# Third layer of a graph network: gathered rows multiplied by the identity into the open edge term, with two term banks

## The chip, the cores and the metric

The kernel runs on one core of one Trainium2 chip. The time is that of one execution on the device in microseconds (us), of the one core that it uses. Its engines are TensorE (PE in the profile, its weight loads PEld), VectorE (DVE), ScalarE (ACT), GpSimd (POOL) and SyncE (SP), each with its own instruction stream; they wait for each other through semaphores, and the DMA queues move data beside them. Work goes through SBUF (the engines' memory) and PSUM (eight banks of 128 x 512 fp32 in which TensorE accumulates).

## The reference

Four graph layers over 6250 nodes of 128 features and 106,250 edges (all four use the same list of edges, sorted by destination). The change is in the third layer, a GATv2 attention with eight heads of 16 features:

```python
xl = (x @ W_l + b_l).reshape(-1, H, O)
xr = (x @ W_r + b_r).reshape(-1, H, O)
ee = (edge_attr @ W_e).reshape(-1, H, O)
m = jax.nn.leaky_relu(xl[src] + xr[dst] + ee, NEG_SLOPE)
logits = jnp.einsum('eho,ho->eh', m, att)
lmax = jax.ops.segment_max(logits, dst, num_segments=N)
exl = jnp.exp(logits - lmax[dst])
denom = jax.ops.segment_sum(exl, dst, num_segments=N)
alpha = exl / (denom[dst] + 1e-16)
msg = xl[src] * alpha[:, :, None]
out = jax.ops.segment_sum(msg, dst, num_segments=N)
```

What the change touches is the sum `xl[src] + xr[dst] + ee` that goes into the leaky relu. All data is fp32.

## The kernel before, in words

The program runs phases one after the other, with a barrier between them: setup, a norm, the edge phase of the first layer, its MLP, a norm, the edge phase of the second layer, its node part, the edge phase of the third layer (`soft_sweep` with layer 2, called by `edge_phase`, from about 2560 to 3680 us of the span), its feed-forward part, and two more sweeps of the same function (layers 3 and 4, the two attention convolutions of the fourth layer). In those two, `full` is false, and none of the changed lines does any work except the list of semaphore names.

The sweep takes the edges in 208 groups of 512 (four blocks of 128). Each engine has a `step(t)` that is written out by hand; `sweep16` unrolls the first 16 steps, runs 12 rounds of a loop of 16 steps, and adds the last ones. A step works on group t in its first part and on older groups in the others: logits of t - 1, maxima and exponentials in batches of four groups, message, scatter and flip of group t - 7 (`LAG`), addition to the sums of t - 8.

What each engine does in the third layer, with lines of the profile:

- GpSimd: four indirect gathers a group (L1254), 128 rows of `xl` each, into one of 16 slots of `rows`. From group 16 on it waits for the message of the group 16 back.
- SP: loads the group's edge attributes, the one-hot of destinations and a window of 64 destination rows (`load_first`), four groups ahead, after the semaphore `edge_term` of the group four back; further loads for the scan and the scatter.
- TensorE, `edge_terms(g)`: it waits for the gather, transposes the four gathered blocks into `rows_bank` (L1327) and signals `rows_T`; then it waits for `z` of the group before, and for the loads, and puts the attributes times `W_e` (L1333) and the destination rows times the one-hot (L1334) into `term_bank`, an accumulation of two matmuls, and signals `edge_term`. Then come the scatter of group t - 7 (four fp32 matmuls, L1368), the logits of group t - 1 (L1341), and the flip of the window (L1375, L1376). Once in four groups there are small matmuls for the maxima and factors (L1385, L1401, L1408, L1414, L1415).
- ScalarE: copies the transposed rows from `rows_bank` into `z`, in SBUF (L1289); the window copy (L1294), the weight columns (L1284), the exponentials (L1298).
- VectorE: the leaky step of group t - 1 in place in `z` (L1518); the addition to the sums (L1454 to L1462); the message multiply (L1509); scans for the maxima (L1471, L1477); and, last in the step but for `carry_on`, the addition of `term_bank` to `z` (L1537), which signals `z`.

`wait_past` is a wait for a count of a semaphore, `settle` an empty instruction that holds the waits ahead of it, `piece(b)` the b-th 128 columns. The other layers use L1352 and L1358 (`dst_logits`, `src_logits`), where a block of columns is multiplied by the identity in an open accumulation.

Of the kernel before, what the change touches and what calls it, by code (L numbers as in the profile page):

```python
# [21 lines left out]
ALU = mybir.AluOpType  # L22
ACT = mybir.ActivationFunctionType
# [8 lines left out]
TPG = 4  # L32
# [17 lines left out]
AROUND = 16  # L50
# [22 lines left out]
def settle(eng):  # L73

    eng.nop(nofuse=True)
# [139 lines left out]
def wait_past(eng, sem, at, n, add):  # L215

    v = at.times(n, add)
    if at.i is not None or v > 0:
        eng.wait_ge(sem, v)
# [225 lines left out]
def piece(b):  # L445
    return slice(b * P, (b + 1) * P)
# [667 lines left out]
def soft_sweep(nc, io, sb, layer):  # L1114
# [3 lines left out]
    full = layer == 2  # L1118
# [6 lines left out]
    phase = f"soft{layer}"  # L1125
    FIRST = AROUND if full else 4 * AROUND
    LAST = G + LAG if full else STEPS * (NCH - 1 + BEHIND) + 14
    names = ("order cleared starts_in cont_in rows_T rows_out edge_term z leaky src_out logits lanes_out running backward fend carry_psum carry shift init_psum init maxima "
             "shifted factor_log weights_lane factor spread weights_T weights_out factor_psum factor_out columns message "
             "scattered window_copied window_T").split()  # L1130
    s = sems(nc, phase, *names, gathered=AROUND, attr=AHEAD, dst_rows=DST, onehotT=4, onehot=4)

    with ExitStack() as ctx:
# [3 lines left out]
        rows = tile("rows", [P, AROUND, TPG, width])  # L1137
# [23 lines left out]
            src_cols = tile("src_cols", [P, TPG, L])  # L1161
            dst_cols = tile("dst_cols", [2 * W, BATCH // 2, L])

        term_bank = sb.psum[:, 0, :]
        rows_bank = sb.psum[:, 1, :]
        lane_bank = [sb.psum[0:L, 2 if full else k, :] for k in range(2)]
        weights_bank = [sb.psum[:, 3 + k, 0:TPG * L] for k in range(2)]
        window_bank = sb.psum[0:W, 5, 0:D + H]
# [15 lines left out]
        def side(g):  # L1184
            return slice(g.slot(2) * W, g.slot(2) * W + W)

        def pair(g):
            return g.slot(8) // 2

        with nc.Block() as block:  # L1190
# [66 lines left out]
            @block.scalar  # L1257
            def _(act):
                def take_sources(g):

                    for j in range(BATCH):
                        x = At(g.i, g.base + j, AROUND)
                        act.wait_ge(s.gathered[x.slot(AROUND)], x.uses(AROUND, 16 * TPG))
                    if g.back(BATCH).exists():
                        act.wait_ge(s.logits, g.back(BATCH).uses(BATCH))
                    first = g.slot(AROUND)
                    settle(act)
                    act.activation(src_cols.rearrange("p t (h j) -> p t h j", j=BATCH),
                                   rows[:, first:first + BATCH, :, D:D + H].rearrange("p j t h -> p t h j"), ACT.Copy).then_inc(s.src_out, 1)

                def step(t):
                    if not full and t.back(BATCH).closes(0):
                        take_sources(t.back(BATCH))
                    g = t.back(BATCH + 3)
                    if g.closes(0):
                        q = g.half()
                        act.wait_ge(s.weights_T, g.uses(BATCH))
                        act.activation(weights[:, q].rearrange("p t l -> p (t l)"), weights_bank[q], ACT.Copy).then_inc(s.weights_out, 1)
                    g = t.back(LAG)
                    if g.exists():  # L1280
                        act.wait_ge(s.weights_out, g.uses(BATCH))
                        wait_past(act, s.scattered, g, 1, -1)
                        j = g.slot(BATCH)
                        act.activation(message[:, g.slot(2), :, D:D + H], weights[:, g.half(), :, j::BATCH], ACT.Copy).then_inc(s.columns, 1)  # L1284
                    g = t
                    if g.exists() and full:
                        act.wait_ge(s.rows_T, g.times(1, 1))
                        wait_past(act, s.logits, g, 1, -1)
                        act.activation(z[:, g.slot(2)], rows_bank, ACT.Copy).then_inc(s.rows_out, 1)  # L1289
                    g = t.back(LAG)  # L1290
                    if g.exists():
                        act.wait_ge(s.scattered, g.times(1, 1))
                        wait_past(act, s.window_T, g, 1, 0)
                        act.activation(window, window_bank, ACT.Copy).then_inc(s.window_copied, 1)  # L1294
                    g = t.back(BATCH + 2)
                    if g.closes(0):
                        act.wait_ge(s.shifted, g.uses(BATCH))
                        act.activation(lanes, lanes, ACT.Exp).then_inc(s.weights_lane, 1)  # L1298
                        act.wait_ge(s.factor_log, g.uses(BATCH))
                        act.activation(factor, growth, ACT.Exp).then_inc(s.factor, 1)  # L1300
                        act.wait_ge(s.factor, g.uses(BATCH))
                        if g.back(BATCH).exists():
                            act.wait_ge(s.factor_psum, g.back(BATCH).uses(BATCH))
                        act.activation(factors, mask, ACT.Copy, scale=factor).then_inc(s.spread, 1)
                    g = t.back(BATCH)
                    if g.closes(0):
                        act.wait_ge(s.logits, g.times(1, BATCH) if full else g.uses(BATCH))
                        if g.back(BATCH).exists():
                            act.wait_ge(s.weights_T, g.back(BATCH).uses(BATCH))
                        act.activation(lanes, lane_bank[g.half()], ACT.Copy).then_inc(s.lanes_out, 1)  # L1310

                    if nodes:
                        if chunk_of(t, 0) is not None:
                            added(act, t)
                        nodes.act_steps(act, t)

                sweep16(nc, act, LAST, step, FIRST)

            @block.tensor
            def _(pe):  # L1320
                def edge_terms(g):
                    k = g.slot(AHEAD)
                    pe.wait_ge(s.gathered[g.slot(AROUND)], g.uses(AROUND, 16 * TPG))
                    wait_past(pe, s.rows_out, g, 1, 0)
                    settle(pe)
                    for b in range(TPG):
                        last = pe.transpose(rows_bank[:, piece(b)], rows[:, g.slot(AROUND), b, :], sb.ident)  # L1327
                    last.then_inc(s.rows_T, 1)
                    wait_past(pe, s.z, g, 1, 0)
                    pe.wait_ge(s.attr[k], g.uses(AHEAD, 16))  # L1330
                    pe.wait_ge(s.dst_rows[k], g.uses(AHEAD, 16))
                    pe.wait_ge(s.onehotT[pair(g)], g.uses(8, 16))
                    pe.matmul(term_bank, sb.L2_We, attrs[:, k], start=True, stop=False)  # L1333
                    pe.matmul(term_bank, dst_rows[side(g), k], onehotT[side(g), pair(g)], start=False, stop=True).then_inc(s.edge_term, 1)  # L1334

                def head_logits(g):
                    j = g.slot(BATCH)
# [85 lines left out]
            def _(v):  # L1423
# [90 lines left out]
                def step(t):  # L1514
                    g = t.back(1)
                    if g.exists() and full:
                        v.wait_ge(s.z, g.times(1, 1))
                        v.scalar_tensor_tensor(z[:, g.slot(2)], z[:, g.slot(2)], 0.2, z[:, g.slot(2)], ALU.mult, ALU.max).then_inc(s.leaky, 1)  # L1518
                    g = t.back(LAG)
                    if g.closes(0):  # L1520
                        q = g.half()
                        v.wait_ge(s.factor_psum, g.uses(BATCH))
                        v.tensor_copy(factor_of[:, q], factor_bank).then_inc(s.factor_out, 1)
                        v.tensor_copy(factor_head[:, q], factor_head_bank).then_inc(s.factor_out, 1)
                    if t.back(LAG + 1).exists():
                        add(t, t.back(LAG + 1))
                    if g.exists():
                        weigh(g)
                    if t.back(BATCH + 1).closes(0):
                        running_max(t.back(BATCH + 1))  # L1530
                    if t.back(BATCH + 2).closes(0):
                        shift_lanes(t.back(BATCH + 2))
                    g = t
                    if g.exists() and full:
                        v.wait_ge(s.edge_term, g.times(1, 1))
                        v.wait_ge(s.rows_out, g.times(1, 1))
                        v.tensor_tensor(z[:, g.slot(2)], term_bank, z[:, g.slot(2)], ALU.add).then_inc(s.z, 1)  # L1537
                    if t.back(BATCH + 1).closes(0):
                        carry_on(t.back(BATCH + 1))

                    if nodes:
                        nodes.dve_steps(v, t)
# [788 lines left out]
```

## Time and profile before

| | us |
|---|---|
| median of 3 runs | 6269.65 (6258.03 to 6273.49) |
| the profiled execution, its own time | 6277.17 |
| its span, first to last instruction | 6275.4 |
| TensorE busy in it | 4602.7 |
| VectorE busy | 2651.8 |
| ScalarE busy | 1468.7 |
| GpSimd busy | 4040.7 |

A busy share is a mean over phases with different limits, so it is read by stretch. Ends of matmuls are modelled and overlap with the next one's start; costs on TensorE are read from start to start. The granted clock is that of TensorE, as a share of full speed (1.00 is 2.4 GHz, 0.50 is 1.2 GHz).

### The profile page before, as it was taken

How to read it: one execution, taken by the hardware profiler on the slowest of the kernel's cores; microseconds unless marked ns; L12 is line 12 of the kernel's file. 1: busy time of each engine (PE TensorE's matmuls, PEld its weight loads, DVE VectorE, ACT ScalarE, POOL GpSimd, SP SyncE). 2: the span in 40 equal slices, each digit the busy share in tenths (PEclk: the TensorE clock that was granted, in tenths of full speed). 3: DMA queues.
4: the chain of work that ended last, by engine and by line, in shares of the span. 5: the costliest groups of instructions: out<-in, count | busy, mean ns of one | idle time of the engine just before them, and what ended most of it. 6: DMA issues, size and time to landing. Idle time of an engine off the chain costs nothing. (4 is left out here: it accounts for less than half of the span.)

```text
span 6275.4 us, 89837 instructions
## 1 busy us (share of the span) xinstructions
PE 4602.7 (73%) x20063; PEld 2911.6 (46%) x20063; DVE 2651.8 (42%) x8097; ACT 1468.7 (23%) x4157; POOL 4040.7 (64%) x4164
## 2 busy tenths in 40 slices
PE   3888888546666666799999978567677756776776
PEld 2666666334444444344444445344344433433443
DVE  3222222320000003577777755455555544555555
ACT  2111111321111113222222236312222211212221
POOL 2777777257777760577777710377777747777775
PEclk9999999855555557899999977566766656667666
DMA  4333333144444431455555510245554534444443
GB/s 123 104 105 104 104 104 105 39 138 105 105 106 105 106 91 30 124 165 164 165 164 165 164 40 14 54 106 110 109 110 108 109 68 107 106 107 107 106 106 76
DMA packets 561841, 663.39 MB, mean 106 GB/s; under 512 B 196749, under 2 KB 392718, under 8 KB 560767
## 3 DMA queue, kind: packets, MB, share of 16 engines
q1 hardware_dynamic: 428479, 385.53, 20.6%
q0 software_dynamic: 133120, 275.45, 19.8%
q14 instruction: 190, 1.56, 0.1%
q8 instruction: 52, 0.85, 0.1%
HBM read 580.89 MB, written 86.45 MB: 106 GB/s over the span
## 5 line engine op out<-in xcount | busy, mean ns | idle before, releaser
L1254 POOL DMA_INDIRECT soft_rows<-table,sources x2496 | 2460.5, 986 | 1422.0 <-issue 1417.4
L1368 PE MATMUL psum<-soft_message,soft_onehot 128*64 128x136 f32 (+2 forms) x4992 | 939.0, 348 | 386.2 <-ACT soft_message L1284 193.1
L1368 PEld LDWEIGHTS psum<-soft_message,soft_onehot 128*64 128x64 f32 x4992 | 743.0, 175 | 818.1 <-issue 586.5
L678 POOL DMA_INDIRECT edges1n_rows<-table,sources x832 | 786.2, 945 | 405.5 <-issue 405.1
L678 POOL DMA_INDIRECT edges0n_rows<-table,sources x832 | 793.8, 954 | 354.0 <-issue 354.0
L1294 ACT ACTIVATE soft_window<-psum 64x136 f32<-64x136 f32 (+2 forms) x624 | 171.5, 275 | 1874.6 <-PE psum L1368 1873.4
L807 PE MATMUL psum<-L_We,edges0n_attrs 64*128 64x128 f32 x1664 | 430.2, 437 | 199.9 <-DVE edges0n_term L918 193.4
L791 PE MATMUL psum<-edges1n_rows,edges1n_onehot 128*64 128x129 f32 x1664 | 399.0, 419 | 204.3 <-DMA edges1n_rows<-table,sources 204.2
L891 DVE TENSOR_TENSOR sums<-sums,psum 128x64 f32 x416 | 90.2, 217 | 999.9 <-PE psum L824 945.2
L807 PEld LDWEIGHTS psum<-L_We,edges0n_attrs 64*128 64x128 f32 x1664 | 369.7, 324 | 282.2 <-DVE edges0n_term L918 182.0
L1460 DVE TENSOR_TENSOR sums<-sums,psum 128x64 f32 x624 | 136.6, 219 | 778.0 <-PE psum L1376 771.8
L918 DVE TENSOR_TENSOR edges0n_term<-psum,edges0n_rows 128x512 f32<-128x512 f32 x208 | 143.8, 691 | 748.9 <-issue 506.9
L791 PEld LDWEIGHTS psum<-edges1n_rows,edges1n_onehot 128*64 128x64 f32 x1664 | 321.1, 219 | 290.8 <-issue 223.7
L1509 DVE TENSOR_TENSOR soft_message<-soft_rows,psum 128x512 f32<-128x512 f32 x624 | 417.8, 670 | 0.2 <-issue 0.2
L791 PE MATMUL psum<-edges0n_message,edges0n_onehot 128*64 128x128 f32 x1664 | 409.1, 428 | 0.0
L1352 PE MATMUL psum<-soft_onehotT,soft_dst_cols 128*16 128x512 f32 (+1 forms) x416 | 322.1, 869 | 54.7 <-DMA soft_dst_cols<-adst 54.7
L791 PEld LDWEIGHTS psum<-edges0n_message,edges0n_onehot 128*64 128x64 f32 x1664 | 325.7, 223 | 43.6 <-issue 40.3
L708 ACT ACTIVATE edges0n_message<-edges0n_term 128x512 f32<-128x512 f32 x208 | 131.0, 630 | 891.2 <-DVE edges0n_term L918 887.7
L1375 PEld LDWEIGHTS psum<-ident,soft_window 64*128 64x128 f32 x624 | 94.9, 152 | 464.3 <-issue 464.3
L1375 PE MATMUL psum<-ident,soft_window 64*128 64x64 f32 x624 | 183.2, 294 | 159.0 <-ACT soft_window L1294 158.4
L774 PE MATMUL psum<-ident,edges1n_onehot 128*64 128x128 f32 x832 | 214.8, 412 | 41.0 <-DMA edges1n_onehot<-onehots 32.1
L1334 PE MATMUL psum<-soft_onehotT,soft_dst_rows 64*128 64x512 f32 x416 | 235.6, 646 | 0.0
(243 smaller groups left out, 6563.8 us busy)
## 6 DMA issues: line engine op xcount, KB each, us to landing
soft_onehotT<-onehotsT SPq DMA_DIRECT2D x312, 256.0 KB
soft_onehot<-onehots SPq DMA_DIRECT2D x624, 128.0 KB, 2.1
soft_attrs<-in_ea128T SPq DMA_DIRECT2D x208, 256.0 KB, 3.1
soft_rows<-table,sources POOLq DMA_INDIRECT x2496
edges0n_attrs<-in_ea64T SPq DMA_DIRECT2D x208, 128.0 KB, 2.6
onehots<-edges0n_onehot SPq DMA_DIRECT2D x208, 128.0 KB, 1.7
edges1n_onehot<-onehots SPq DMA_DIRECT2D x208, 128.0 KB
onehotsT<-edges1n_flat SPq DMA_DIRECT2D x208, 128.0 KB, 2.5
```

Source lines behind the costliest of these rows:

```text
L678: pool.indirect_dma_start(rows[:, k, t, :], None, table, bass.IndirectOffsetOnAxis(sb.sources[:, g * TPG + t:g * TPG + t + 1], 0)).then_in ...
L774: last = pe.transpose(onehotT_bank[:, piece(k)], onehot[:, g.slot(8), k], sb.ident)
L791: last = pe.matmul(window_bank[:, 0 if narrow else k, :], onehot[:, g.slot(8), k], what, start=not narrow or k == 0, stop=not narrow or k ...
L807: last = pe.matmul(out, attrs[:, g.slot(AHEAD), piece(k)], sb.L0_We if layer == 0 else sb.L2_We, start=True, stop=not soft)
L918: v.tensor_tensor(term[:, g.slot(2)], term_bank[g.slot(2)].rearrange("p (t n) -> p t n", t=TPG), rows[:, g.slot(8)], ALU.add).then_inc(s.t ...
L1254: pool.indirect_dma_start(rows[:, k, t, :], None, table[0:NCH * CN], bass.IndirectOffsetOnAxis(sb.sources[:, g * TPG + t:g * TPG + t + 1], ...
L1294: act.activation(window, window_bank, ACT.Copy).then_inc(s.window_copied, 1)
L1334: pe.matmul(term_bank, dst_rows[side(g), k], onehotT[side(g), pair(g)], start=False, stop=True).then_inc(s.edge_term, 1)
L1352: pe.matmul(lane_bank[g.half()], dst_cols[:, j // 2], onehotT[:, pair(g)], start=j == 1, stop=False).then_inc(s.edge_term, 2)
L1368: last = pe.matmul(window_bank, onehot[:, k, b], message[:, g.slot(2), b, :], start=b == 0, stop=b == TPG - 1)
L1375: pe.transpose(window_T[:, 0:W], window[:, 0:D], sb.ident[0:W, 0:W])
L1509: v.tensor_tensor(message[:, g.slot(2), :, 0:D].rearrange("p t (h c) -> p t h c", h=H), rows[:, g.slot(AROUND), :, 0:D].rearrange("p t (h ...
```

## The change

Each group's sum `xl[src] + xr[dst] + ee` is now made wholly in PSUM. TensorE puts the attribute and the destination terms into a bank first; then it waits for the gather and multiplies each gathered block by the identity into the same open accumulation, where before it was transposed into a bank of its own. Two term banks take turns in place of one term bank and one rows bank, so TensorE waits for the `z` of two groups back. ScalarE copies the finished sum into `z` and signals `z`; VectorE's addition is gone, and its leaky step waits for ScalarE. The semaphores `rows_T` and `rows_out` are gone.

```diff
-        term_bank = sb.psum[:, 0, :]
-        rows_bank = sb.psum[:, 1, :]
+        term_bank = [sb.psum[:, k, :] for k in range(2)]
...
                     if g.exists() and full:
-                        act.wait_ge(s.rows_T, g.times(1, 1))
+                        act.wait_ge(s.edge_term, g.times(1, 1))
                         wait_past(act, s.logits, g, 1, -1)
-                        act.activation(z[:, g.slot(2)], rows_bank, ACT.Copy).then_inc(s.rows_out, 1)
+                        act.activation(z[:, g.slot(2)], term_bank[g.slot(2)], ACT.Copy).then_inc(s.z, 1)
...
                 def edge_terms(g):
                     k = g.slot(AHEAD)
-                    pe.wait_ge(s.gathered[g.slot(AROUND)], g.uses(AROUND, 16 * TPG))
-                    wait_past(pe, s.rows_out, g, 1, 0)
-                    settle(pe)
-                    for b in range(TPG):
-                        last = pe.transpose(rows_bank[:, piece(b)], rows[:, g.slot(AROUND), b, :], sb.ident)
-                    last.then_inc(s.rows_T, 1)
-                    wait_past(pe, s.z, g, 1, 0)
+                    bank = term_bank[g.slot(2)]
+                    wait_past(pe, s.z, g, 1, -1)
                     pe.wait_ge(s.attr[k], g.uses(AHEAD, 16))
                     pe.wait_ge(s.dst_rows[k], g.uses(AHEAD, 16))
                     pe.wait_ge(s.onehotT[pair(g)], g.uses(8, 16))
-                    pe.matmul(term_bank, sb.L2_We, attrs[:, k], start=True, stop=False)
-                    pe.matmul(term_bank, dst_rows[side(g), k], onehotT[side(g), pair(g)], start=False, stop=True).then_inc(s.edge_term, 1)
+                    settle(pe)
+                    pe.matmul(bank, sb.L2_We, attrs[:, k], start=True, stop=False)
+                    pe.matmul(bank, dst_rows[side(g), k], onehotT[side(g), pair(g)], start=False, stop=False)
+                    pe.wait_ge(s.gathered[g.slot(AROUND)], g.uses(AROUND, 16 * TPG))
+                    settle(pe)
+                    for b in range(TPG):
+                        last = pe.matmul(bank[:, piece(b)], rows[:, g.slot(AROUND), b, :], sb.ident, start=False, stop=b == TPG - 1)
+                    last.then_inc(s.edge_term, 1)
...
-                    g = t
-                    if g.exists() and full:
-                        v.wait_ge(s.edge_term, g.times(1, 1))
-                        v.wait_ge(s.rows_out, g.times(1, 1))
-                        v.tensor_tensor(z[:, g.slot(2)], term_bank, z[:, g.slot(2)], ALU.add).then_inc(s.z, 1)
```

## Rows read from the trace of the kernel before

**Rows 1.** The page's first line.

```profile
span 6275.4 us, 89837 instructions
```

**Rows 2.** Busy time by stretch: length, busy time by engine, clock, DMA share, GB/s.

```profile
2600.00:2605.00 5.00, 5.00 (x8) 0.86 (x6) 1.68 (x5) 1.53 (x3) 3.78 (x5) 0.50 0.32 83
...
2611.00:3629.00 1018.00, 995.13 (x4478) 464.41 (x4476) 727.92 (x1947) 297.14 (x826) 776.32 (x793) 1.00 0.57 165
```

**Rows 3.** TensorE in order of time, one group: start, duration, what it is.

```profile
3049.76 0.66 PE L1327 MATMUL psum<-ident,soft_rows 128*128 128x128 f32 x4
3050.25 1.02 PE L1333 MATMUL psum<-soft_attrs,L_We 128*128 128x512 f32 x2
3051.21 1.12 PE L1334 MATMUL psum<-soft_onehotT,soft_dst_rows 64*128 64x512 f32 x2
3052.26 1.14 PE L1368 MATMUL psum<-soft_message,soft_onehot 128*64 128x136 f32 x8
3053.33 1.04 PE L1341 MATMUL psum<-soft_z,att 128*32 128x512 f32 x2
...
3054.56 0.66 PE L1327 MATMUL psum<-ident,soft_rows 128*128 128x128 f32 x4
```

**Rows 4.** Waits of TensorE, 2611 to 3660 us: total us, times, longest.

```profile
PE psum L1368 <- DVE soft_message L1509: 14.3, 12, 1.3
PE psum L1408 <- ACT soft_lanes L1298: 9.0, 50, 0.2
```

**Rows 5.** TensorE in order of time: one round of 16 groups, its waiting starts.

```profile
2907.10 1.11 PE L1368 MATMUL psum<-soft_message,soft_onehot 128*64 128x136 f32 x8 [1.07 <-DVE soft_message L1509]
...
2919.52 0.40 PE L1408 MATMUL psum<-ident,soft_lanes 32*128 32x32 f32 x4 [0.19 <-ACT soft_lanes L1298]
...
2940.08 0.40 PE L1408 MATMUL psum<-ident,soft_lanes 32*128 32x32 f32 x4 [0.18 <-ACT soft_lanes L1298]
...
2990.59 1.11 PE L1368 MATMUL psum<-soft_message,soft_onehot 128*64 128x136 f32 x8 [1.19 <-DVE soft_message L1509]
```

**Rows 6.** VectorE in order of time, at a turn of the loop.

```profile
2984.63 0.69 DVE L1537 TENSOR_TENSOR soft_z<-psum,soft_z 128x512 f32<-128x512 f32 x1 [1.04 <-PE psum L1334]
2987.72 0.69 DVE L1518 SCALAR_TENSOR_TENSOR soft_z<-soft_z 128x512 f32<-128x512 f32 x1 [2.39 <-issue]
...
2989.76 0.69 DVE L1509 TENSOR_TENSOR soft_message<-soft_rows,psum 128x512 f32<-128x512 f32 x1
```

**Rows 7.** GpSimd in order of time: a gather, the sixteenth after it, the last.

```profile
2911.30 1.11 POOL L1254 DMA_INDIRECT soft_rows<-table,sources  x1 [0.30 <-issue]
...
2931.74 1.24 POOL L1254 DMA_INDIRECT soft_rows<-table,sources  x1 [0.31 <-issue]
...
3628.96 0.94 POOL L1254 DMA_INDIRECT soft_rows<-table,sources  x1 [0.30 <-issue]
```

**Rows 8.** TensorE in order of time: transposes of group 6 and of the last group.

```profile
2598.90 0.63 PE L1327 MATMUL psum<-ident,soft_rows 128*128 128x128 f32 x4 [2.21 <-DMA soft_rows<-table,sources]
...
3653.11 0.66 PE L1327 MATMUL psum<-ident,soft_rows 128*128 128x128 f32 x4
```

**Rows 9.** One line, L1358, in layers 3 and 4: count, min/median/max ns.

```profile
L1358 PE MATMUL psum<-ident,soft_src_cols x832: 272/418/421, 4032.0 to 6229.8; 128*16 128x128 f32 x84, 128*4 128x128 f32 x83
```

**Rows 10.** TensorE in order of time, second layer's node part, at clock 1.00.

```profile
2405.50 0.49 PE L1786 MATMUL psum<-L_W,layer_h_in 128*128 128x128 f32 x2
2405.82 0.39 PE L1787 MATMUL psum<-L_W,layer_sum_in 128*128 128x128 f32 x2
2406.05 0.39 PE L1788 MATMUL psum<-L_W,layer_h_in 128*128 128x128 f32 x2
```

**Rows 11.** Groups by line, 2560 to 3680 us: count, busy us, mean ns, idle before.

```profile
L1518 DVE SCALAR_TENSOR_TENSOR soft_z<-soft_z 128x512 f32<-128x512 f32 x208 | 142.8, 686 | 31.4 <-issue 26.4
L1537 DVE TENSOR_TENSOR soft_z<-psum,soft_z 128x512 f32<-128x512 f32 x208 | 140.6, 676 | 122.9 <-PE psum L1334 122.9
L1289 ACT ACTIVATE soft_z<-psum 128x512 f32<-128x512 f32 x208 | 124.3, 597 | 219.6 <-PE psum L1327 214.4
```

More of the change, by code:

```diff
@@ L1127, in soft_sweep @@
     LAST = G + LAG if full else STEPS * (NCH - 1 + BEHIND) + 14
-    names = ("order cleared starts_in cont_in rows_T rows_out edge_term z leaky src_out logits lanes_out running backward fend carry_psum carry shift init_psum init maxima "
+    names = ("order cleared starts_in cont_in edge_term z leaky src_out logits lanes_out running backward fend carry_psum carry shift init_psum init maxima "
              "shifted factor_log weights_lane factor spread weights_T weights_out factor_psum factor_out columns message "
```

## The prediction

> **What bounds the kernel now.** The change touches one stage, the sweep of the third layer, so I look for that stage's limit and not the program's. The span is 6275.4 us [rows 1]; the profiled execution took 6277.17 us, 7.5 us over the median of the three runs (6269.65 us). I make the sum against the profiled execution and add the same difference to the median.
>
> First the busy time by stretch: from 2611 to 3629 us TensorE is busy for 995.13 of 1018.00 us, 97.8%, at a granted clock of 1.00, its upper level (2.4 GHz), while VectorE has 727.92 us, ScalarE 297.14 and GpSimd 776.32 [rows 2]. That names TensorE, but a busy share can hide slack, so the second view is TensorE in order of time over one plain group [rows 3]. Read the start times, not the durations (ends overlap): transposes at 3049.76, attribute matmul 3050.25, destination matmul 3051.21, scatter 3052.26, logits 3053.33 (the flip of the window follows them), and the next transposes at 3054.56. That is 4.80 us with no gap.
>
> Third, the waits of TensorE from 2611 to 3660 us: 14.3 us in 12 times on VectorE's message, 9.0 us in 50 times on the exponentials, nothing else [rows 4]. The 12 waits come once a round of the 16-group loop: scatters that waited start at 2907.10 and 2990.59, 83.49 us apart, while the plain beat of four groups is 20.56 us (2919.52 to 2940.08) [rows 5]; four beats make 82.24 us, and the waiting adds 1.25. Its cause stands in VectorE's timeline: the addition into z at 2984.63, then 2.39 us of idle "issue" before the leaky step at 2987.72 (its loop turns over), so the message multiply starts only at 2989.76 and the scatter waits [rows 6].
>
> Fourth, GpSimd, the only near rival. Sixteen gathers take 20.44 us (2911.30 to 2931.74) [rows 7], almost TensorE's beat of 20.56. At group 6 TensorE waited 2.21 us for its rows (2598.90); the last group's transposes start at 3653.11 [rows 8], 24 us after the last gather was issued at 3628.96 [rows 7]. TensorE therefore falls slowly behind the gathers: **TensorE is the bound from group 7 on, GpSimd close under it.** Whatever is added to TensorE goes to the end; what is taken away is soon capped by the gathers.
>
> **The change, part by part.**
>
> *Removed on TensorE:* four transposes a group, from 3049.76 to 3050.25: 0.49 us [rows 3].
>
> *Added on TensorE:* four matmuls with the 128 gathered edges as weights and the identity as the moving 128 columns, accumulating. The kernel already multiplies by the identity in this way at L1358: 832 instructions for 4 matmuls x 52 batches x 2 layers, so two instructions to an fp32 matmul [rows 9], where a transpose is one [rows 3]. So four become eight. No row has this exact shape in this stage. The scatter, eight instructions with 64-column weights and 136 moving columns, takes 1.07 us from its start to the next (3052.26 to 3053.33) [rows 3]; scaled to 128 columns 1.01 us. With full 128-column weights at the upper clock there are L1787 to L1788, 0.23 us a matmul (2405.82 to 2406.05), and L1786 to L1787, 0.32 us [rows 10]. Four of them: 0.92 us at the least, 1.28 us at the most. I take 1.03 us, nearest to the scatter, which is the same run of eight in the same stage, with a little for the wider weights. The net is 1.03 - 0.49 = **0.54 us a group** (bounds 0.43 and 0.79). The Trainium skill ("TensorE: Matmul & The Clock Gate", section Terms) says that transpose mode is four times faster for FP32; by that the part would be 4 x 0.49 = 1.96 us. The rows speak for twice, not four times; it stands as a rival below.
>
> From group 7 to 207 are 201 groups: 201 x 0.54 = **+108.5 us** (86 to 159).
>
> *Order and waits on TensorE.* Edge and destination terms now go ahead of the wait for the gather. In the steady part that wait is over long before, so the move costs nothing there; the cover is the gathers' lead, which grows (were it gone, the gathers' beat of 20.44 us would set the pace, which is no slower than today's). In the first seven groups there is no scatter and TensorE waits for gathers anyway, so the longer identity part is hidden in those waits, and the two long matmuls now run inside them. After the wait at 2598.90 the clock stands at 0.50, the lower level, from 2600 to 2605 us [rows 2]. About 2 us of matmuls (3050.25 to 3052.26 in the plain group, [rows 3]) move into the wait and some of the slow stretch may go: I take -4 us (0 to -8). The extra settling step may cost nothing measurable; the step to the scatter has the same kind of wait and is in the 4.80 us.
>
> *Removed on VectorE:* the addition into z, 208 x 0.676 us [rows 11], 141 us of an engine with slack. It matters at one place: it is the last step ahead of the loop's turnover. Without it the 2.39 us begin right after the preceding message multiply, while TensorE is in the group's edge terms, and those are 0.54 us longer too. The message should come over 1 us earlier; TensorE's waits at the turn are 1.3 us at the longest. I take all 14.3 us back: **-14 us** (0 to -14). The 50 waits on the exponentials stay: their chain (start of the shift, VectorE, ScalarE) and TensorE's work beside it are not changed.
>
> *ScalarE:* it still makes one 128x512 copy a group, but of the finished sum, so it starts after the last identity matmul instead of after the transposes. Its wait has the columns and the window copy around it: the window copy waits for the scatter, which ends over 1 us later, so nothing behind is held. VectorE's leaky step then waits for ScalarE. The logits that need it come one step later, behind a whole edge part and a scatter (over 4 us), while copy (0.60 us) and leaky step (0.69 us) take about 1.3 us [rows 11]: hidden, and were it not, TensorE would lose that part of 1.3 us a group that is bare. With two term banks TensorE waits for the copy of two groups back: never.
>
> *Queues:* SP's loads wait for the edge term four groups back and have three groups of lead. GpSimd waits for the message 16 groups back; being faster now than TensorE, it will stop there in the second half, some nine groups ahead of need, at no cost.
>
> Sum: 108.5 - 14 - 4 = **+90 us** on the profiled execution, 6367 us; on the median 6269.65 + 90 = **6360 us**.
>
> **The rivals.** 0.3% (19 us) is about what a measurement of this kernel can tell from no change.
>
> A. *The identity part costs no more than the transposes did.* The point from which the sign turns is (14 + 4) / 201 = 0.09 us a group. Then the turn's waits and the start are all that is left, -14.3 - 8 = -22 us, 6248 us, and the gathers' 20.44 us a beat allow no more. For it: the same data and the same identity, and the smaller load on VectorE. Against: two instructions a matmul at L1358, eight starts in the scatter. Chance 0.04. A landing within 19 us either way, through a half-sized cost: 0.04.
>
> B. *Weight loads are exposed at each matmul* (L1786's 0.32 us is the pattern, [rows 10]): 201 x 0.79 - 18 = +141 us, 6411 us. For it: consecutive weights differ in each of the four matmuls, and with full width. Against: the transposes load full weights too and start every 0.12 us. Chance 0.15.
>
> C. *The turnover wait stays*, since the leaky step now hangs on ScalarE's copy: +104 us, 6374 us. This lies inside my range; chance 0.15.
>
> D. *An identity matmul in full fp32 takes four times a transpose,* each of its partial products streamed by itself: four times 0.49 us, net 1.47 us a group, 201 x 1.47 - 18 = +277 us, 6547 us. For it: the transposes are the only fp32 work here with one instruction to a block, so something is left out in them. Against: it makes 0.49 us a matmul, and the dearest row has 0.32 [rows 10]. The rule of the Trainium skill's page above is the one that would give this; no row here bears it out. Chance 0.03.
>
> E. *The change does nothing*, were TensorE's rows only modelled and the gathers the real pace: then GpSimd would have to wait for nothing and TensorE to wait for gathers, but after 2611 us it waits for none [rows 4]. It is within the 0.04 of no change.
>
> **How the numbers follow.** My forecast (net 0.43 to 0.65, with the turn's waits gone) has 0.59, C 0.15, B 0.15, D 0.03, no change 0.04, A 0.04. Cheapest end: 201 x 0.43 - 14 - 8 = +64, and 6 us for the spread of runs: 6328. Dear end: B's 6411 with some spread: 6420. Slower by over 0.3%: 0.92; within: 0.04; faster: 0.04.
>
> **What would show it.** In the profile after: eight instructions a group on the identity line, spanning about 1.03 us; the beat of four groups 20.56 + 2.16 = 22.7 us, and a round of 16 near 90.9 us instead of 83.5; no waits of the scatter on VectorE's message at the turns; VectorE some 141 us less busy; GpSimd with new waits on the message in the second half; clock still 1.00; every other stage unchanged. I am wrong if the beat stays at 20.6 (A, E), if it exceeds 23.7 (B, D), or if TensorE shows new waits on ScalarE or VectorE.

## The result and the profile after

The changed kernel takes 6403.74 us (median of 8 runs, 6395.46 to 6408.35) against 6273.82 us of the kernel before (8 runs, 6258.03 to 6288.39): ratio 1.0205, 95% interval 1.0192 to 1.0219, **about 130 us slower**. The prediction was +90 us, 6360 us, with a range to 6420 us.

The page of the changed kernel, its first lines (busy time, share, instructions):

```profile
span 6407.6 us, 91111 instructions
...
PE 4764.9 (74%) x20895; PEld 3039.4 (47%) x20895; DVE 2516.6 (39%) x7889; ACT 1468.2 (23%) x4157; POOL 4093.7 (64%) x4164
```

The span is 132.2 us longer than in [rows 1]. Busy time by stretch, columns as in [rows 2]:

```profile
2600.00:2605.00 5.00, 3.44 (x16) 1.50 (x15) 2.35 (x6) 0.60 (x1) 3.82 (x4) 1.00 0.52 138
...
2611.00:3750.00 1139.00, 1127.89 (x5261) 576.63 (x5260) 601.30 (x1746) 296.99 (x827) 829.95 (x800) 1.00 0.49 147
```

TensorE is busy for 1127.89 of 1139.00 us, 99.0%, at clock 1.00: it is the bound still, and in this execution the slow stretch at 2600 us (0.50 in [rows 2]) is gone. TensorE in order of time (start, duration, what it is), the answer to [rows 3] and [rows 5]:

```profile
2611.66 1.12 PE L1328 MATMUL psum<-soft_attrs,L_We 128*128 128x512 f32 x2
...
2914.80 0.40 PE L1408 MATMUL psum<-ident,soft_lanes 32*128 32x32 f32 x4 [0.18 <-ACT soft_lanes L1297]
...
2938.15 0.40 PE L1408 MATMUL psum<-ident,soft_lanes 32*128 32x32 f32 x4 [0.17 <-ACT soft_lanes L1297]
...
2944.70 1.10 PE L1328 MATMUL psum<-soft_attrs,L_We 128*128 128x512 f32 x2 [0.16 <-issue]
...
3009.22 1.12 PE L1328 MATMUL psum<-soft_attrs,L_We 128*128 128x512 f32 x2
3010.28 1.12 PE L1329 MATMUL psum<-soft_onehotT,soft_dst_rows 64*128 64x512 f32 x2
3011.33 1.16 PE L1333 MATMUL psum<-ident,soft_rows 128*128 128x128 f32 x8
3012.42 1.14 PE L1368 MATMUL psum<-soft_message,soft_onehot 128*64 128x136 f32 x8
...
3014.73 1.13 PE L1328 MATMUL psum<-soft_attrs,L_We 128*128 128x512 f32 x2
...
3038.30 1.10 PE L1328 MATMUL psum<-soft_attrs,L_We 128*128 128x512 f32 x2 [0.16 <-issue]
...
3781.37 1.13 PE L1328 MATMUL psum<-soft_attrs,L_We 128*128 128x512 f32 x2
```

From start to start the attribute part takes 1.06 us (0.96 in [rows 3]), the destination part 1.05 (1.05), the identity part 1.09 (the transposes 0.49). The beat of four groups is 2938.15 - 2914.80 = 23.35 us against 20.56 [rows 5], so +0.70 us a group. A round of 16 takes 93.60 us (2944.70 to 3038.30): four beats and 0.20 us, where before 1.25 us of waiting came on top.

Waits from 2611 to 3800 us: total, times, longest; TensorE, then GpSimd, then VectorE:

```profile
PE psum L1408 <- ACT soft_lanes L1297: 10.4, 51, 1.6
PE psum L1368 <- DVE soft_message L1509: 3.7, 3, 1.4
PE psum L1328 <- issue: 1.8, 11, 0.2
...
POOL soft_rows L1253 <- DVE soft_message L1509: 91.6, 132, 1.3
...
DVE soft_z L1518 <- ACT soft_z L1288: 261.4, 101, 3.0
```

The 12 waits for the message at the turns [rows 4] are gone; the three left belong to the last groups. VectorE now waits for ScalarE's copy and GpSimd for the message, both without holding TensorE.

In the profiled executions the 132.2 us are: 7.5 us because the sweep began later (first gather at 2568.54 against 2561.08 us; in the experiments below it lies between 2555.8 and 2568.7 us, so that is the spread of the phases ahead), -2.5 us from the first gather to group 7 (2611.66), **+123.3 us from group 7 to the last group** (2611.66 to 3781.37, against 2606.73 to 3653.11), and 3.9 us from there to the end. Group 7 in the kernel before:

```profile
2606.73 1.12 PE L1327 MATMUL psum<-ident,soft_rows 128*128 128x128 f32 x4
```

### The profile page after: what moved, and what is told of

Same layout as the page of the kernel before. It is cut to its first block and busy times, and to the rows that moved or that the text cites. A ratio compares the mean times of both kernels' runs of the same rounds, so it can differ in the third digit from the quotient of the medians.

```text
span 6407.6 us, 91111 instructions
## 1 busy us (share of the span) xinstructions
PE 4764.9 (74%) x20895; PEld 3039.4 (47%) x20895; DVE 2516.6 (39%) x7889; ACT 1468.2 (23%) x4157; POOL 4093.7 (64%) x4164
## 5 line engine op out<-in xcount | busy, mean ns | idle before, releaser
L1253 POOL DMA_INDIRECT soft_rows<-table,sources x2496 | 2514.9, 1008 | 1502.4 <-issue 1410.5
L1352 PE MATMUL psum<-soft_onehotT,soft_dst_cols 128*16 128x512 f32 (+1 forms) x416 | 335.1, 902 | 55.4 <-DMA soft_dst_cols<-adst 55.4
L1288 ACT ACTIVATE soft_z<-psum 128x512 f32<-128x512 f32 x208 | 124.2, 597 | 748.4 <-PE psum L1333 704.4
L1333 PEld LDWEIGHTS psum<-ident,soft_rows 128*128 128x128 f32 x1664 | 202.1, 192 | 162.9 <-issue 162.9
```

The lines of the kernel that those rows point to most:

```text
L1253: pool.indirect_dma_start(rows[:, k, t, :], None, table[0:NCH * CN], bass.IndirectOffsetOnAxis(sb.sources[:, g * TPG + t:g * TPG + t + 1], ...
L1333: last = pe.matmul(bank[:, piece(b)], rows[:, g.slot(AROUND), b, :], sb.ident, start=False, stop=b == TPG - 1)
L1352: pe.matmul(lane_bank[g.half()], dst_cols[:, j // 2], onehotT[:, pair(g)], start=j == 1, stop=False).then_inc(s.edge_term, 2)
```

## The experiments

The identity part accounts for 1.09 - 0.49 = 0.60 us of the 0.70, near my 0.54; but the attribute part, whose instructions nobody touched, also grew by 0.10. The question was what the new instructions cost, what the new order costs, and why. In the diffs T are the transposes, A the attribute, D the destination and I the identity part. No kernel leaves work out.

**One half each: the matmul without the order, the order without the matmul** (both on the kernel before).

```diff
 e1_matmul_alone
-last = pe.transpose(rows_bank[:, piece(b)], rows[...], sb.ident)
+last = pe.matmul(rows_bank[:, piece(b)], rows[...], sb.ident, start=True, stop=True)
 e2_order_alone
-wait gathered; T; A; D
+A; D; wait gathered; T
```

> The kernel before, with only the four transposes replaced by four identity matmuls into the same rows bank; order, waits, banks and VectorE's addition stay. Theory: the changed kernel's 0.70 us a group on TensorE are 0.60 us of the identity part (1.09 us in place of 0.49) and 0.10 us because the attribute matmul now comes first behind a wait. So here only the 0.60: the beat of four groups goes from 20.56 to 22.96 us, the waits at the loop's turn stay but shrink from about 1.2 to about 0.6 us because the edge part is longer, and the time is 201 x 0.60 - 7 = +113 us (ratio 1.018). Rival: the whole 0.70 us comes with the identity matmuls, wherever they stand: beat 23.35 us, +133 us.

> The kernel before, with only the order turned: attribute and destination matmuls ahead of the wait for the gather and of the transposes, which keep their own bank; VectorE still adds. Theory: the attribute matmul, first behind a wait, costs 0.10 us a group more: beat 20.96 us, about +19 us (ratio 1.003), less 2 to 3 us saved at the start of the sweep. Rival (the 0.10 us belongs to the identity matmuls or the two banks): beat 20.56 us, within 5 us of before.

e1: ratio 1.0153 (1.0128 to 1.0177), beat 22.57 us. e2: ratio 1.0090 (1.0069 to 1.0111), beat 21.34 us. TensorE of e1, in order of time, across a turn:

```profile
2937.84 1.16 PE L1327 MATMUL psum<-ident,soft_rows 128*128 128x128 f32 x8
2938.83 1.02 PE L1333 MATMUL psum<-soft_attrs,L_We 128*128 128x512 f32 x2
2939.79 1.12 PE L1334 MATMUL psum<-soft_onehotT,soft_dst_rows 64*128 64x512 f32 x2
2941.62 1.11 PE L1368 MATMUL psum<-soft_message,soft_onehot 128*64 128x136 f32 x8 [0.72 <-DVE soft_message L1509]
```

In the old order the identity part takes 0.99 us, twice the transposes, and A stays at 0.96 us: +0.50 us a group, less than both cases of the expectation had (0.60 and 0.70). The order alone, with the transposes kept, costs (21.34 - 20.56) / 4 = **0.19 us a group that I had priced at nothing**, and more than either case of its expectation (0.10 or none). The two halves, 0.69 us, add up to the whole, 0.70. In e2's total of about 57 us stands something else too. TensorE of e2, in order of time, a plain beat and one across a turn:

```profile
2900.47 0.40 PE L1409 MATMUL psum<-ident,soft_lanes 32*128 32x32 f32 x4 [0.17 <-ACT soft_lanes L1298]
...
2921.80 0.40 PE L1409 MATMUL psum<-ident,soft_lanes 32*128 32x32 f32 x4 [0.17 <-ACT soft_lanes L1298]
...
2946.43 0.40 PE L1409 MATMUL psum<-ident,soft_lanes 32*128 32x32 f32 x4 [0.17 <-ACT soft_lanes L1298]
```

The turn adds 24.63 - 21.34 = 3.29 us, where it added 1.25 us before. In this order VectorE's addition ahead of the turn waits 1.93 us for ScalarE's copy (2926.13; 1.04 in [rows 6]), and the scatter 1.46 us for the message (2932.01). That is some 24 us over 12 turns, beside 201 x 0.19 = 38 us.

**The changed kernel with its order turned back, and without the two settling steps.**

```diff
 e3_identity_first
-A; D; wait gathered; I
+wait gathered; I; A; D
 e4_no_settling
-settle(pe); A; D; wait gathered; settle(pe); I
+A; D; wait gathered; I
```

> The changed kernel with the identity matmuls ahead of the attribute and destination matmuls, behind the wait for the gather; banks, copy and VectorE as in the changed kernel. Theory: the attribute matmul follows other matmuls again and loses its 0.10 us, so the beat falls from 23.35 to 22.95 us; 20 us less than the changed kernel, 2 to 3 us of it lost at the start: about +112 us over the kernel before (ratio 1.018). Rival (the 0.10 us comes from the open accumulation in two banks): beat 23.35 us, +130 us.

> The changed kernel without the two empty settling instructions in the edge part. Theory: what holds the attribute matmul's weights back is the wait ahead of it, not the empty instruction, so the beat stays at 23.35 us and the time at +130 us. Rival: the empty instruction does it, and the beat falls by 0.4 us (one of them matters) to 0.8 us (both): 110 to 90 us over the kernel before.

e3: ratio 1.0138 (1.0114 to 1.0162), beat 22.57 us, lower than either case of its expectation (22.95 and 23.35), A 0.96 and I 0.99 us again. e4: ratio 1.0214 (1.0188 to 1.0239), beat 23.35 us: the settling steps are free. e3 and e1 have the same TensorE work and order; e1 has VectorE's addition, e3 has not (it also has the two banks and ScalarE's later copy). e1's round is 91.20 us, 0.92 us above four beats, and it waits 7.6 us in 10 times for the message; e3 has no such wait. So the waits at the turn went with the addition, as forecast, though no run took the addition away alone.

**Is it the wait in the middle, or who is neighbour of whom?** (both on the changed kernel)

```diff
 e6_gather_wait_ahead
-A; D; wait gathered; I
+wait gathered; A; D; I
 e7_destination_first
-A; D; wait gathered; I
+D; A; wait gathered; I
```

> The changed kernel with the wait for the gather put with the other waits, ahead of the attribute matmul; the order attribute, destination, identity stays, with no wait inside. The order costs 0.20 us a group beyond the 0.50 us of the identity matmuls (beat 23.35 us against 22.57 us with the identity first). First theory: a stop for a wait inside the edge part costs it; then the beat falls to 22.95 us or to 22.57 us. Rival: it is the switch between weights of other shapes (the destination matmul has 64 rows, identity and attribute matmul have 128 by 128, the scatter has 64 columns), which are neighbours in another way here; then the beat stays at 23.35 us.

> The changed kernel with the destination matmul ahead of the attribute matmul: order destination, attribute, wait for the gather, identity. Theory of the stop for a wait: two groups of matmuls with a wait between them as in the changed kernel, beat 23.35 us. Theory of the shape of the weights: attribute and identity matmuls with equal 128 by 128 weights now stand side by side, the beat falls by 0.4 us for one switch less, to 22.95 us, or to 22.57 us.

e6: ratio 1.0224 (1.0209 to 1.0239), beat 23.35 us: not the wait. e7: ratio 1.0113 (1.0098 to 1.0128), beat 22.17 us, a fall of 0.30 us a group by swapping two matmuls that write the same bank, more than the expectation had (0.10 or 0.20). What differs among A, D and I is the height of the weights: D has 64 rows, like the flip of the window; the others have 128.

**The rows themselves.** The destination tile is cleared once, and D multiplies all 128 rows, half of them zeros, with the same columns and as many instructions.

```diff
 e8_full_rows (changed kernel), e9_before_full_rows (kernel before)
-pe.matmul(bank, dst_rows[side(g), k], onehotT[side(g), pair(g)], ...)
+pe.matmul(bank, dst_rows[:, k], onehotT[:, pair(g)], ...)
 e10_full_rows_dst_first
-A; D; wait gathered; I
+D (128 rows); A; wait gathered; I
```

> The changed kernel; the destination matmul multiplies all 128 rows of the destination tile (the other half was cleared once and stays zero) instead of the 64 of its side. The result is the same, the moving columns and the instruction count too. Theory (a switch between weights of 64 and of 128 rows costs about 0.1 us an instruction; here attribute, destination and identity then follow each other without one, and only the flip of the window still has 64 rows): the destination part falls towards 0.96 us and the group from 5.50 to 5.1 to 5.3 us; beat of four groups 20.4 to 21.4 less what the flip still costs, at the most 22.4 us; ratio to the kernel before 1.003 to 1.014. Rival (the extra 0.20 us a group comes from the place of the parts, not from their rows): group 5.50 us, beat 23.35 us, ratio 1.021.

> e8_full_rows with the destination matmul ahead of the attribute matmul, as e7_destination_first has it with 64 rows. Theory of the rows: with all three parts at 128 rows their order no longer matters, so the beat is that of e8_full_rows within 0.2 us; against e7_destination_first (22.17 us) it shows what 64 rows beside the flip were worth. Rival (the place of the destination matmul decides): beat near 22.17 us with 128 rows as with 64, whatever e8_full_rows shows.

e8: ratio 1.0088 (1.0061 to 1.0114), beat 21.78 us. e10: 1.0076 (1.0050 to 1.0102), beat 21.77 us. TensorE of e8, then of e10, in order of time:

```profile
3009.16 1.13 PE L1330 MATMUL psum<-soft_attrs,L_We 128*128 128x512 f32 x2
3010.12 1.02 PE L1331 MATMUL psum<-soft_onehotT,soft_dst_rows 128*128 128x512 f32 x2
3010.98 1.05 PE L1335 MATMUL psum<-ident,soft_rows 128*128 128x128 f32 x8
3011.97 1.14 PE L1370 MATMUL psum<-soft_message,soft_onehot 128*64 128x136 f32 x8
```

```profile
3008.55 1.13 PE L1330 MATMUL psum<-soft_onehotT,soft_dst_rows 128*128 128x512 f32 x2
3009.51 1.02 PE L1331 MATMUL psum<-soft_attrs,L_We 128*128 128x512 f32 x2
3010.37 1.05 PE L1335 MATMUL psum<-ident,soft_rows 128*128 128x128 f32 x8
```

With twice the rows D falls from 1.05 to 0.86 us, A from 1.06 to 0.96, I from 1.09 to 0.99, and which of A and D goes first no longer matters. Whichever stands behind the flip takes 0.96, the one in the middle 0.86. So it is the rows and not the place among the three. The weight loads (PEld) show how; of the changed kernel, then of e8:

```profile
3014.72 0.30 PEld L1328 LDWEIGHTS psum<-soft_attrs,L_We 128*128 128x128 f32 x2
3015.78 0.29 PEld L1329 LDWEIGHTS psum<-soft_onehotT,soft_dst_rows 64*128 64x128 f32 x2 [0.76 <-issue]
3016.83 0.97 PEld L1333 LDWEIGHTS psum<-ident,soft_rows 128*128 128x128 f32 x8 [0.76 <-issue]
```

```profile
3009.70 0.19 PEld L1331 LDWEIGHTS psum<-soft_onehotT,soft_dst_rows 128*128 128x128 f32 x1 [0.24 <-issue]
3010.12 0.19 PEld L1331 LDWEIGHTS psum<-soft_onehotT,soft_dst_rows 128*128 128x128 f32 x1 [0.24 <-issue]
3010.55 0.19 PEld L1335 LDWEIGHTS psum<-ident,soft_rows 128*128 128x128 f32 x1 [0.24 <-issue]
```

In e8 the first load for D starts at 3009.70, 0.42 us ahead of its matmul (3010.12), and the first for I at 3010.55, 0.43 us ahead of 3010.98: each lies under the matmul in front of it. In the changed kernel, where the height switches from 128 to 64 and back, the loads start only with their own part (3015.78, 3016.83). The Trainium skill ("TensorE: Matmul & The Clock Gate", section The mechanism) says that weight loads overlap matmuls in flight only when their row groups differ, and also names loads into a background buffer. Weights of 128 rows and of 64 of these rows share row groups, so the loads that stay with their own part agree with the first rule; those for the same 128 rows, which run ahead in e8, do not fit it. The measurement decides, and whether these go into such a buffer no run shows. Row groups that do differ occur in e7, where D stands next to the flip. The flip's window lies in the first 64 partitions, and D's rows in the other 64 in every second group. TensorE of e7, in order of time, in such a group:

```profile
3011.33 0.27 PE L1375 MATMUL psum<-ident,soft_window 64*128 64x64 f32 x1
3011.33 0.69 PE L1328 MATMUL psum<-soft_onehotT,soft_dst_rows 64*128 64x512 f32 x1
3011.44 0.22 PE L1376 MATMUL psum<-ident,soft_window 64*8 64x64 f32 x1
```

D's first instruction starts together with the flip, which agrees with the first rule. This is a part of e7's fall: A and I as neighbours (0.97 and 0.98 us, 3007.33 to 3008.30 to 3009.28) make about 0.2 of the 0.30 us.

**Could the kernel before gain by either finding?** e5 gives VectorE's message multiply the first place in its step (kernel before); e9 is the diff above.

```diff
 e5_message_first
+weigh(t.back(LAG))
 leaky step of t.back(1)
...
-weigh(t.back(LAG))
```

> The kernel before, with VectorE's message multiply of the third layer moved to the front of its step, ahead of the leaky step and the additions. Nothing else. Theory: the 14.3 us in which TensorE waits at the loop's turns come from VectorE's 2.4 us turnover standing ahead of leaky step, additions and message; with the message first it starts some 2 us earlier and the waits go: a round of 16 groups falls from 83.49 to 82.3 us, time 12 to 15 us less than before (ratio 0.998). Rival: the waits only move to another work of VectorE (the flip's addition), a round stays at 83.5 us and the time within 4 us.

> The kernel before; only the destination matmul uses all 128 rows as in e8_full_rows. Theory of the rows: the destination part falls from 1.05 us towards 0.96 us, so the group from 4.80 to about 4.65 us and TensorE's beat from 20.56 to about 20.0 us, under the gathers' 20.44 us for 16 transfers; from then on TensorE waits for gathers and gains 0.12 us a beat over 50 beats, with the turn waits partly hidden: -6 to -16 us, ratio 0.9975 to 0.999. If the gathers lengthen as in e5_message_first: ratio 1.000 to 1.003. Rival (rows do not matter): beat 20.56 us, the turn waits unchanged, ratio 1.000.

e5: ratio 1.0024 (1.0014 to 1.0034). e9: 1.0053 (1.0037 to 1.0069). Both expectations fell: neither is faster, and e9 is slower than even its second case (1.000 to 1.003). TensorE's waits, 2611 to 3660 us, of e5 and then of e9:

```profile
PE psum L1327 <- DMA soft_rows<-table,sources: 40.2, 34, 1.3
```

```profile
PE psum L1329 <- DMA soft_rows<-table,sources: 68.7, 103, 1.6
...
PE psum L1370 <- DVE soft_message L1510: 8.8, 11, 1.3
```

e5's turn waits are gone, and a plain group of e9 takes 4.61 us instead of 4.80; but both now wait for gathers, which became slower than they were. TensorE of e9, in order of time:

```profile
3009.35 1.02 PE L1335 MATMUL psum<-soft_attrs,L_We 128*128 128x512 f32 x2
3010.21 1.02 PE L1336 MATMUL psum<-soft_onehotT,soft_dst_rows 128*128 128x512 f32 x2
3011.17 1.14 PE L1370 MATMUL psum<-soft_message,soft_onehot 128*64 128x136 f32 x8
```

These rows also bound what was said of the height. Both A and D have 128 rows on either side here; A takes 0.86 us, D 0.96. Behind D stands the scatter, with 128 rows but 64 columns, and its first load starts only at 3011.16, with its own part. So a change of height is not the only thing that leaves a load bare, that is, not under the matmul in front. Whether here it is the change of width or the scatter's own waits, no run separates.

Gathers from 2611 to 3600 us (busy us, mean ns), of before, e5 and e9:

```profile
L1254 POOL DMA_INDIRECT soft_rows<-table,sources x770 | 754.4, 980 | 234.8 <-issue 230.8 <-DVE soft_message L1509 4.0
```

```profile
L1254 POOL DMA_INDIRECT soft_rows<-table,sources x738 | 764.9, 1037 | 224.9 <-issue 224.9
```

```profile
L1256 POOL DMA_INDIRECT soft_rows<-table,sources x734 | 765.9, 1044 | 223.7 <-issue 221.0 <-DVE soft_message L1510 2.7
```

The cap of 20.44 us for sixteen gathers, on which I had counted, is not a constant: at 1037 or 1044 ns with 0.30 us between two of them, sixteen take about 21.4 to 21.5 us. No run here beats the kernel before; the best forms of the change are e10 (ratio 1.0076) and e8 (1.0088), whose intervals overlap.

## Why the prediction was right, and where it was not

- **The bound, the sign and the range** held: TensorE is the bound before and after, and +130 us lies between my +58 and +150.
- **The identity part** held nearly: e1 and e3 measure 0.99 us and +0.50 us a group where I took 1.03 and +0.54; 201 x 0.50 = 101 us of 108.5. The scatter was the right row to scale. The rule of four times for FP32 (the Trainium skill, "TensorE: Matmul & The Clock Gate", section Terms), which would have made 1.96 us of the transposes' 0.49, is not borne out here: the factor is two. Rival B, exposed weight loads at each identity matmul (1.28 us), is out too, although its 6411 us came near the result: in the changed kernel the load is bare at the edges of a part (I 1.09 us against 0.99), not at each of its four matmuls.
- **The step that failed is "the move costs nothing there".** I looked at the wait for the gather, which was indeed over long before, and not at which matmuls became neighbours. In the new order A stands between the 64-row flip and the 64-row D, and I behind D; in the old one the transposes stood behind the flip and A behind them, with 128 rows each, so that A's load ran under them. Losing that costs 0.20 us a group ((23.35 - 22.57) / 4, the changed kernel against e3), 201 x 0.20 = 40 us. My sign for it, a beat of 22.7 us, missed by 0.65 us; a full round should have taken 90.9 us and took 93.60. That the total lay inside the range is owed to the width that I gave to the identity part, not to a case that I had seen.
- **The turn's waits**: held. They are gone in the changed kernel and in e3, and not in e1, which keeps the addition; e5 loses them as well by putting the message ahead of VectorE's other work. That fits the cause given, a message that comes late at the turn. Rival C is out.
- **The start**: -2.5 us of the -4 us, with the clock at 1.00 as I had looked for, but in one execution. In e2 and e4, which also have A and D ahead of the wait, the clock still fell (0.50 from 2615 to 2620 us, 0.66 from 2605 to 2610 us), and from the first gather to the first scatter e8 takes 49.8 us, no less than the kernel before (49.6; the changed kernel 46.3). That the order brings this gain is not shown.
- **ScalarE, SP, GpSimd, settling**: held at nothing. GpSimd waits 91.6 us for the message, VectorE 261.4 us for ScalarE, and TensorE for neither in the steady part; e4 shows the settling steps free.

With the measured terms: 101 + 40 - 14 + 1.8 (the short "issue" waits) - 2.5 = +126 us, against the measured +130 (interval 120 to 137).

## What to carry to other kernels

When matmuls are moved, list the partitions of the weights of each and its neighbours: a change between 64 and 128 rows cost about 0.1 us on each side of it here, also on instructions that were not edited, and filling a 64-row operand with zeros to 128 rows bought it back. A cap worked out from an engine's rows at one rhythm (the gathers' 20.44 us) need not hold at another. And a step priced at nothing because its wait is hidden still has to be priced for what it does to the order on its own engine.

## What the runs showed of the hardware that was not expected

- 128 rows with half of them zeros are faster here than 64 rows. A part of 512 fp32 columns (A or D) takes 0.86 us where its own first load and that of the next part are both hidden (D in e8), 0.96 where one of them is bare (A in e8, D in e9), and 1.05 where both are (D in the changed kernel).
- GpSimd's gathers lengthen beside some of VectorE's work: in the kernel before, those beside the two scans (L1471, L1477) take 1.24 and 1.19 us instead of 0.94. The Trainium skill ("SBUF — State Buffer", section SBUF: two separate sides) says that VectorE and GpSimd share a port pair which one of them holds for a whole instruction, VectorE among others in a step with two inputs in SBUF, against a GpSimd step that reads SBUF. The trace agrees only in part: the scans are such steps, but so are L1498 and L1500, and the gathers beside them (2978.42 and 2979.67) take 0.94 us. No run took the scans away. Why there are more long gathers in e5 and e9, whose VectorE does no more work, stays open; that its steps fall on other gathers is a guess that was not tried. Open too is e8, where the gathers' mean is 1059 ns and neither TensorE nor GpSimd waits for the other in the steady part, although both keep the same pace.
